# Self attention by strips in fours, with undivided probabilities

## The chip, the cores and the metric

The kernel runs on the 8 cores of one Trainium2 chip. Each core has a TensorE (PE in the profile; its weight loads are PEld), a VectorE (DVE), a ScalarE (ACT), a GpSimd (POOL) and a SyncE (SP) that issues DMAs. The engines run their own instruction streams and wait for each other through semaphores. The metric is the device time in microseconds of the slowest core.

## The reference

Two decoder layers over x of shape (4, 256, 128), float32, 16 heads of 8 dimensions. Each layer is a self attention, a cross attention over a context of 64 tokens and a mixture of 8 experts (2 chosen per token), each followed by a residual sum and a layer norm. The change touches the first self attention:

```
Q = x @ Wq.T + bq;  K = x @ Wk.T + bk;  V = x @ Wv.T + bv        # heads of 8
scores = Q K^T / sqrt(8) + sigmoid(et_gate) * time_bias[pos] + is_gate
attn = softmax(scores, axis=-1)
context = attn @ V      # laid out by (head, batch, token), reshaped to (4, 256, 128)
x = layernorm(x + context @ Wo.T + bo)
```

Through that reshaping one output batch element holds four heads of all four batch elements. The cross attention that follows takes q from x and k, v from the context, adds a bias, and is normed in the same way.

## The kernel before

Two cores share one batch element of the output; rows are worked on in two tiles of 128, q = 0 and 1. For self attention each core computes 16 items, four heads times four batch elements, over 256 queries and 256 keys. Queries and keys lie in 128 rows: a strip of 32 rows for each batch element, and in it four heads of 8 rows. An item is written as step `s` from 0 to 15 and goes through five steps (names as in the order and in the functions):

- `mask`: the query rows of all other items are set to zero in a copy (`QB`), on VectorE for the first three and on GpSimd for thirteen.
- `scores`: two matmuls of that copy, all 128 rows deep, with the keys; each shows as two records for float32.
- `exps`: VectorE adds the bias and takes the minimum of the negated scores (one custom instruction for each half, line 1227, with a read of the accumulator behind it); ScalarE takes the exponential in place and sums it (line 935, with a read of the sum).
- `finish`: VectorE takes the reciprocal of the sums (line 1234) and scales the probabilities (line 1236).
- `turn`: TensorE transposes four blocks of 128 x 128 (line 595), ScalarE copies them out of PSUM (line 921).

After four items `values` multiplies four turned items with value columns that are padded to 32 (`a0_vals`), into four strips of output rows at once, and ScalarE copies the 64 columns out. After eight items `a0_out` is the output projection of tile 0; `add`, `var` and `normed` are the residual sum, the statistics (GpSimd computes the power -0.5) and the norm. The cross attention's steps are called `x0_...`.

The order of steps is one list for all engines; every engine walks it and executes its part of each step, in order. Up to item 8 the list comes from `attention()`, from there to the second layer it is written out by hand in `MIDDLE`. PSUM has 8 banks, taken in turn from small pools (`SCORES`, `TURNS`, `OUTS`, `REST`); taking a bank waits until its last content was read. `BUSY` gives numbers of matmuls that TensorE does only to stay occupied ahead of a step (two records each), `EARLY` such a number before the first pack of inputs.

SyncE issues six packs of inputs (lines 524 to 527): the first three at once, the fourth, fifth and sixth when 4, 8 and 16 items have their exponentials. The first pack holds x and the projection weights, the second the identity and the time bias, the third what the rest of self attention and the first cross attention need, the fourth the first experts, the fifth the second layer's attentions, the sixth the last experts. All matmuls go through a helper at line 543, so that line stands for many steps in the profile.

Of the kernel before, what the change touches and what calls it, by code (L numbers as in the profile page):

```python
# [31 lines left out]
P = 128  # L32
# [22 lines left out]
FIRST_MASKS = 3  # L55
# [21 lines left out]
LATE = {"fourth": 4, "fifth": 8, "sixth": H}  # L77


def attention(kind, items, mask_ahead):  # L80


    rounds = []
    for i in range(-1, items + 3):
        r = []
        if 0 <= i + mask_ahead < items and i + mask_ahead >= FIRST_MASKS:
            r.append(("mask", kind, i + mask_ahead))
        if i + 1 < items:
            r.append(("scores", kind, i + 1))
        if 0 <= i < items:  # L90
            r.append(("exps", kind, i))
        if 0 <= i - 1 < items:
            r.append(("finish", kind, i - 1))
        if 0 <= i - 2 < items:
            r.append(("turn", kind, i - 2))
        if i >= 3 and (i - 3) % G4 == G4 - 1:
            r.append(("values", kind, (i - 3) // G4))
        if r:
            rounds.append(r)
    return rounds  # L100
# [88 lines left out]
scores a0 9, exps a0 8, scores a0 10, turn a0 6, finish a0 7, mask a0 12, exps a0 9, finish a0 8, turn a0 7,  # L189
mask a0 13, scores a0 11, finish a0 9, turn a0 8, exps a0 10, scores a0 12, values a0 1, mask a0 14, exps a0 11,  # L190
turn a0 9, finish a0 10, exps a0 12, mask a0 15, a0_out 0, scores a0 13, finish a0 11, add a0 0, turn a0 10,
scores a0 14, var a0 0, exps a0 13, finish a0 12, turn a0 11, scores a0 15, finish a0 13, exps a0 14, exps a0 15,
turn a0 12, normed a0 0, values a0 2, x0_turn 0, turn a0 13, finish a0 14, finish a0 15, x0_turned 0, turn a0 14,
turn a0 15, values a0 3, x0_query 0, a0_out 1, x0_queried 0, add a0 1, x0_scores 0 0, var a0 1, x0_biased 0 0,
normed a0 1, x0_scores 0 1, x0_turn 1, x0_less 0 0, x0_turned 1, x0_biased 0 1, x0_query 1, x0_exp 0 0, x0_queried 1,
# [20 lines left out]

def first_masks(kind):
    return [("mask", kind, s) for s in range(FIRST_MASKS)]


def order():
    yield ("a0_project",)
# [90 lines left out]

SCORES, TURNS, OUTS, REST = (0, 1, 2), (3, 4), (5,), (6, 7)
YS = (5, 3, 4)
F1_UPS = (0, 1, 2, 7)
D1_TURN, D1_O = (6,), (5,)
# [1305 lines left out]
```

## Time and profile before

| | before |
|---|---|
| time, median of 3 runs | 192.08 us (191.98 to 192.29) |
| profiled execution, its own time | 192.35 us |
| its span, slowest core (7) | 189.7 us |
| spans of the cores | 187.6 to 189.7 us |
| busy: TensorE, its weight loads | 169.2 us (89%), 126.4 us |
| busy: VectorE, ScalarE, GpSimd | 116.3 us (61%), 84.2 us, 46.6 us |
| first reduction of self attention | 11.32 us |
| norm of tile 1 behind self attention | 52.09 us |

Times in the profile count from the start of the span. A row of the timeline gives the start, the duration (of all its records, where it has more than one), the engine, the line, the operation, the written and read names and, in square brackets, how long the engine stood idle before it and for whom it waited. The chain of waits goes from the last instruction back to what released each step. Ends of matmuls are modelled, so the distance between starts says more than a duration.

### The profile page before, as it was taken

How to read it: one execution, taken by the hardware profiler on the slowest of the kernel's cores; microseconds unless marked ns; L12 is line 12 of the kernel's file. 1: busy time of each engine (PE TensorE's matmuls, PEld its weight loads, DVE VectorE, ACT ScalarE, POOL GpSimd, SP SyncE). 2: the span in 40 equal slices, each digit the busy share in tenths (PEclk: the TensorE clock that was granted, in tenths of full speed). 3: DMA queues.
4: the chain of work that ended last, by engine and by line, in shares of the span. 5: the costliest groups of instructions: out<-in, count | busy, mean ns of one | idle time of the engine just before them, and what ended most of it. 6: DMA issues, size and time to landing. Idle time of an engine off the chain costs nothing.

```text
span 189.7 us, 4407 instructions; the slowest of 8 cores (187.6 to 189.7 us)
## 1 busy us (share of the span) xinstructions
PE 169.2 (89%) x1656; PEld 126.4 (67%) x1656; DVE 116.3 (61%) x371; ACT 84.2 (44%) x205; POOL 46.6 (25%) x68
## 2 busy tenths in 40 slices
PE   7869997987979989899799999999988999779991
PEld 7758876866658989799655533442577466468991
DVE  0188999880578357756268975941235688642853
ACT  2146678874043872231400646467501575632320
POOL 8268195100110101249394000000004000014001
PEclk9999999997999999999999999999999999999998
DMA  5800857008950000000000000000000000000000
GB/s 139 260 17 0 253 198 232 0 3 268 312 183 0 5 0 0 0 3 3 0 5 0 0 0 3 2 0 3 2 0 0 3 0 3 0 3 0 2 0 14
DMA packets 1284, 9.11 MB, mean 48 GB/s; under 512 B 240, under 2 KB 496, under 8 KB 752
## 3 DMA queue, kind: packets, MB, share of 16 engines
q1 hardware_dynamic: 1264, 8.84, 14.7%
q8 instruction: 13, 0.21, 0.5%
q14 instruction: 7, 0.06, 0.1%
HBM read 8.77 MB, written 0.07 MB: 47 GB/s over the span
## 4 chain that ended last, share of the span: by engine, by line
PE 55%; DVE 12%; issue 11%; POOL 8%; ACT 7%; DMA 5%; SPq 0%; POOLq 0%; DVEq 0%; ACTq 0%
PE PS L543 44%; DMA of_third<-in_third 5%; PE PS L595 4%; POOL QB L1105 2%; DVE least L1241 2%; PE PS L845 2%; POOL QB L1110 2%; DVE QB L1363 1%; DVE acc L1414 1%; PE PS L757 1%; PE PS L556 1%; PE PS L779 1%; ACT PT L921 1%; DVE x_mx L1366 1%; ACT PR L935 1%
## 5 line engine op out<-in xcount | busy, mean ns | idle before, releaser
L543 PE MATMUL PS<-of_second 128*128 128x128 f32 x202 | 27.4, 283 | 2.2 <-DVEq L1283 1.1
L543 PEld LDWEIGHTS PS<-of_second 128*128 128x128 f32 x202 | 24.7, 195 | 6.1 <-issue 2.5
L1262 DVE TENSOR_REDUCE d_top<-PS 128x2 f32<-128x512 f32 x32 | 20.1, 686 | 5.4 <-PE PS L543 4.8
L1116 POOL TENSOR_TENSOR rstd<-mv,neghalf 128x1 f32<-128x1 f32 x9 | 5.0, 555 | 73.9 <-DVE mv L1305 73.9
L935 ACT ACTIVATE PR<-PR,least 128x256 f32<-128x256 f32 x32 | 16.0, 501 | 8.8 <-DVE least L1227 8.5
L543 PE MATMUL PS<-QB,d_k 32*128 32x512 f32 x64 | 19.4, 631 | 0.3 <-DVE d_top L1262 0.3
L543 PE MATMUL PS<-QB,d_qs 32*128 32x512 f32 x64 | 19.3, 630 | 0.0
L543 PE MATMUL PS<-k_all,QB 128*128 128x256 f32 x64 | 16.4, 387 | 2.2 <-POOL QB L1096 1.4
L983 ACT ACTIVATE PR<-PS 128x512 f32<-128x512 f32 x16 | 9.1, 597 | 14.8 <-PE PS L543 14.5
L543 PEld LDWEIGHTS PS<-k_all,QB 128*128 128x128 f32 x64 | 11.1, 190 | 4.3 <-POOL QB L1096 1.8
L1236 DVE TENSOR_SCALAR PR<-PR,recip 128x256 f32<-128x256 f32 x32 | 13.4, 459 | 0.6
L921 ACT COPY PT<-PS 128x512 f32<-128x512 f32 (+1 forms) x20 | 11.1, 553 | 2.6 <-PE PS L845 1.5
L1227 DVE CUSTOM_DVE_ANT_0 PR<-PS,bias_neg 128x256 f32<-128x256 f32 x32 | 12.0, 417 | 0.1
L1096 POOL TENSOR_SCALAR QB<-q_neg,of_first 128x256 f32<-128x256 f32 x13 | 12.0, 936 | 0.0
L595 PE MATMUL PS<-of_second,PR 128*128 128x128 f32 x64 | 9.8, 276 | 2.3 <-issue 1.2
L1120 POOL TENSOR_TENSOR rstd<-mv,neghalf 128x2 f32<-128x2 f32 x2 | 1.4, 714 | 42.3 <-DVE mv L1320 42.3
L983 ACT ACTIVATE PT<-PS 128x512 f32<-128x512 f32 x16 | 8.6, 614 | 4.8 <-PE PS L543 4.8
L595 PEld LDWEIGHTS PS<-of_second,PR 128*128 128x128 f32 x64 | 7.3, 140 | 5.1 <-issue 4.3
L543 PEld LDWEIGHTS PS<-QB,d_qs 32*128 32x128 f32 x64 | 6.5, 183 | 5.8 <-issue 4.9
L1105 POOL TENSOR_SCALAR QB<-d_k,d_only 128x128 f32<-128x128 f32 x14 | 8.2, 608 | 5.4 <-DVEq L1438 5.4
L543 PEld LDWEIGHTS PS<-QB,d_k 32*128 32x128 f32 x64 | 6.7, 183 | 3.9 <-DVE QB L1269 2.1
L543 PE MATMUL PS<-fT,of_sixth 128*128 128x128 f32 x72 | 9.1, 276 | 0.0
(211 smaller groups left out, 321.2 us busy)
## 6 DMA issues: line engine op xcount, KB each, us to landing
of_sixth<-in_sixth SPq DMA_DIRECT2D x1, 3456.0 KB, 13.7
of_fourth<-in_fourth SPq DMA_DIRECT2D x1, 2056.0 KB, 10.9
of_fifth<-in_fifth SPq DMA_DIRECT2D x1, 1057.0 KB, 6.2
of_third<-in_third SPq DMA_DIRECT2D x1, 1025.0 KB, 9.5
of_first<-in_first SPq DMA_DIRECT2D x1, 586.0 KB, 6.7
of_second<-in_second SPq DMA_DIRECT2D x1, 320.0 KB, 7.5
d_w<-in_fifth SPq DMA_DIRECT2D x16, 4.0 KB
out<-X SPq DMA_DIRECT2D x1, 64.0 KB, 1.6
```

What stands on the lines that cost most here:

```text
L543: return pe.matmul(o, l, r, start=start, stop=stop, skip_group_check=True)
L595: last = pe.transpose(PS[:, i, kt * T + qt * P:kt * T + (qt + 1) * P], probs(s, qt)[:, kt * P:(kt + 1) * P], ident)
L845: last = pe.transpose(PS[:, i, kb * P:(kb + 1) * P], PR[:, s % RING, kb * P:(kb + 1) * P], ident)
L921: act.copy(dst, src(i)).then_inc(banks.free[i], 1)
L935: last = act.activation(probs(s, qt), probs(s, qt), ACT.Exp, scale=-1.0, bias=least[:, s, qt, 0:1], accum_out=sums[:, s, qt, 0:1])
L983: act.activation(d1_probs(g, kt, i), PS[:, k, :], ACT.Exp).then_inc(banks.free[k], 1)
L1096: pool.tensor_scalar(QB[:, s, :], q_neg[:, 0, :], mask[:, m:m + 1], None, ALU.mult).then_inc(masked_p, 1)
L1105: last = pool.tensor_scalar(d1_km[:, g, j, q * P:(q + 1) * P], d1_k[:, g, q * P:(q + 1) * P], d1_only[:, j:j + 1], None, ALU.mult)
L1116: pool.tensor_tensor(rstd[:, q:q + 1], mv[:, q, 1:2], neghalf[:, :], ALU.pow).then_inc(rstd_new, 1)
L1227: last = dve.tensor_tensor_reduce(out=probs(s, qt), in0=PS[:, i, qt * T:(qt + 1) * T], in1=bias_neg[:, qt, :], scale=1.0, scalar=HIGHEST, ...
L1236: last = dve.tensor_scalar(probs(s, qt), probs(s, qt), recip[:, s, qt, 0:1], None, ALU.mult)
L1262: dve.tensor_reduce(d1_top[:, g % 2, qt, :, at:at + 1].rearrange("p j w -> p (j w)"), PS[:, k, :].rearrange("p (j t) -> p j t", j=2), AX.X ...
```

## The change

What changes, in the order in which the kernel runs:

- SyncE issues the third pack only when the second has arrived, the fourth when four items have their exponentials, the fifth and the sixth when tile 1 has its norm behind self attention (`x_new`).
- Warm-up before the first pack falls from 16 to 10 matmuls; 4 such matmuls (`LATER`) come ahead of the values' projection, 3 ahead of block 4.
- VectorE makes the row sums of the mask (`d1_only`, in the first pack) and the gates' small steps ahead of the query. A mask now keeps one head in all four strips, so there are four of them: the first on VectorE, three on GpSimd, ahead of its wait for the third pack.
- `a0_four` makes the scores of four items: eight matmuls, each 32 rows deep, each strip into a bank of its own.
- Probabilities are not divided. ScalarE's exponentials have no sum; `finish` is gone. `a0_output` multiplies the turned probabilities twice, with columns of ones (`a0_ones`) into 64 more columns and with the values; `a0_taken` on VectorE takes the reciprocal of the first and multiplies.
- Copies of turned blocks go to VectorE for even items and to ScalarE for odd ones.
- The order is `a0_cycle(g)`: scores of group g + 1, then the four turned blocks of group g, with the output of group g - 1 between them.
- In the hand-written order behind it the last blocks, outputs, norm steps and the cross attention's first steps are set anew.
- The scale of the cross attention's query moves to its keys. Two accumulating matmuls of the first experts swap their order.

```diff
-LATE = {"fourth": 4, "fifth": 8, "sixth": H}
+LATE = ("fourth", "fifth", "sixth")
+def a0_cycle(g):
+    h = G4 * (g + 1)
+    steps = [("a0_block", h - 4), ("a0_block", h - 3), ("a0_copy", h - 4), ("a0_copy", h - 3)]
+    steps.insert(0, ("a0_four", g + 1))
+    if g > 0:
+        steps.append(("a0_output", g - 1))
+    steps += [("a0_block", h - 2), ("a0_block", h - 1)]
+    steps += [(name, h + n) for n in range(G4 - 1) for name in ("a0_least", "a0_exp")]
+    steps += [("a0_least", h + G4 - 1), ("a0_copy", h - 2), ("a0_copy", h - 1)]
+    if g > 0:
+        steps.append(("a0_taken", g - 1))
+    return steps + [("a0_exp", h + G4 - 1)]
...
+a0_block 12, a0_block 13, a0_copy 12, a0_copy 13, a0_out 0, add a0 0, var a0 0, x0_context, a0_output 2, a0_block 14,
+normed a0 0, a0_copy 14, x0_turn 0, x0_turned 0, a0_block 15, a0_taken 2, x0_query 0, a0_copy 15, x0_queried 0, x0_scores 0 0,
+x0_biased 0 0, x0_less 0 0, x0_exp 0 0, a0_output 3, a0_taken 3, x0_scores 0 1, a0_out 1, x0_biased 0 1, add a0 1,
+x0_probs 0 0, x0_placed 0 0, var a0 1, x0_less 0 1, normed a0 1, x0_exp 0 1, x0_turn 1, x0_turned 1, x0_query 1,
...
     yield ("a0_project",)
-    yield from first_masks("a0")
     yield ("a0_bias",)
+    yield ("a0_four", 0)
+    yield ("a0_values",)
+    for s in range(G4):
+        yield ("a0_least", s)
+        yield ("a0_exp", s)
+    yield ("a0_valued",)
+    for g in range(G4 - 1):
+        yield from a0_cycle(g)
     yield from middle()
...
+A0_SCORES, A0_TURNS, A0_REST, X0_KV = (0, 1, 2, 7), (3, 4, 6), (6,), (0,)
-EARLY = 16
+EARLY = 10
+LATER = 4
...
             for p in PACKS:
-                if p in LATE:
-                    sp.wait_ge(exp_new, LATE[p])
+                if p == "third":
+                    sp.wait_ge(arrived["second"], N_IN)
+                if p == LATE[0]:
+                    sp.wait_ge(exp_new, G4)
+                elif p in LATE:
+                    sp.wait_ge(x_new, X_NEW[("a0", 1)])
...
+            def a0_four(g):
+                if g == 0:
+                    banks.await_read(pe, "a0_k")
+                    pe.wait_ge(masked, 1)
+                else:
+                    pe.wait_ge(masked_p, g)
+                places = []
                 for tt in range(QT):
+                    for b in range(B):
+                        if tt == 0:
+                            places.append(banks.take(pe, ("a0_s", G4 * g + b), A0_SCORES))
+                        rows = slice(STRIP * b, STRIP * (b + 1))
+                        last = mm(PS[:, places[b], tt * T:(tt + 1) * T], QB[rows, g, tt * P:(tt + 1) * P],
+                                  k_all[rows, 0, :])
+                        if tt == QT - 1:
+                            last.then_inc(banks.full[places[b]], 1)
...
+            def a0_output(g):
...
+                for o, vals in ((n, None), (0, a0_vals)):
+                    for r in range(RS):
+                        places = slice(PADV - HD * r, PADV - HD * r + STRIP)
+                        for kt in reversed(range(QT)):
+                            for j in range(G4):
+                                s = G4 * g + j
+                                last = mm(PS[STRIP * j:STRIP * (j + 1), i, o:o + n],
+                                          a0_ones[:, places] if vals is None else vals[:, kt, s, places],
+                                          PT[:, s % RING, kt * T + r * n:kt * T + (r + 1) * n],
+                                          r == 0 and kt == QT - 1, r == RS - 1 and kt == 0)
                 last.then_inc(banks.full[i], 1)
...
-            def finish(kind, s):
-                dve.wait_ge(exp_new, s + 1)
-                link(dve.reciprocal(recip[:, s, :, 0], sums[:, s, :, 0]))
-                for qt in range(QT):
-                    last = dve.tensor_scalar(probs(s, qt), probs(s, qt), recip[:, s, qt, 0:1], None, ALU.mult)
-                last.then_inc(probs_new, 1)
+            def a0_taken(g):
+                n = US * AS
+                i = banks.await_full(dve, ("a0_y", g))
+                link(dve.reciprocal(a0_r[:, g % 2, :], PS[:, i, n:2 * n]))
+                dve.tensor_tensor(a0_heads[:, g // 2, :, g % 2, :], PS[:, i, 0:n].rearrange("p (u a) -> p u a", a=AS),
+                                  a0_r[:, g % 2, :].rearrange("p (u a) -> p u a", a=AS), ALU.mult).then_inc(banks.free[i], 1)
```

## Rows read from the trace of the kernel before

**Rows 1.** Span and mean granted TensorE clock of two cores.
```profile
core 6: 189.5 us, clock 0.991
...
core 7: 189.7 us, clock 0.987
```

**Rows 2.** Stretches of core 7: length, busy by engine, clock, DMA share, GB/s.
```profile
44.00:48.00 4.00, 2.96 (x70) 2.77 (x70) 0.00 (x0) 0.94 (x3) 0.00 (x0) 0.60 1.02 339
...
152.00:156.00 4.00, 3.84 (x33) 2.55 (x33) 3.50 (x9) 3.07 (x8) 0.00 (x0) 1.00 0.00 0
```

**Rows 3.** Timeline of core 7: start, duration, engine, line, operation, [idle before, releaser].
```profile
45.09 1.94 PE L543 MATMUL PS<-PT,a_vals 128*32 128x64 f32 x64 [1.04 <-ACT PT L921]
...
52.09 0.34 DVE L1309 TENSOR_SCALAR X<-y,mv,rstd 128x128 f32<-128x128 f32 x1
...
55.07 0.35 DVE L1355 TENSOR_SCALAR x_q<-PS,of_third 128x128 f32<-128x128 f32 x1 [0.48 <-PE PS L543]
...
60.80 0.68 DVE L1371 TENSOR_TENSOR QB<-QB,x_mx 128x512 f32<-128x512 f32 x1
...
64.50 0.37 DVE L1427 TENSOR_TENSOR lam<-of_fifth 128x8 f32<-128x8 f32 x2
```

**Rows 4.** Timeline of core 6, the same steps.
```profile
44.97 1.10 PE L543 MATMUL PS<-PT,a_vals 128*32 128x64 f32 x64 [1.04 <-ACT PT L921]
...
50.54 0.34 DVE L1309 TENSOR_SCALAR X<-y,mv,rstd 128x128 f32<-128x128 f32 x1
```

**Rows 5.** Timeline of core 7, two heads of self attention.
```profile
27.23 0.41 DVE L1227 CUSTOM_DVE_ANT_0 PR<-PS,bias_neg 128x256 f32<-128x256 f32 x1
...
28.03 0.51 ACT L935 ACTIVATE PR<-PR,least 128x256 f32<-128x256 f32 x1 [0.27 <-DVE least L1227]
...
29.06 0.41 DVE L1227 CUSTOM_DVE_ANT_0 PR<-PS,bias_neg 128x256 f32<-128x256 f32 x1
```

**Rows 6.** Chain of waits, self attention: start, duration, work.
```profile
27.94 0.44 PE PS L595 x4
...
29.86 0.86 PE PS L543 x4
```

**Rows 7.** DMA issues: KB each and us to landing.
```profile
of_first<-in_first SPq DMA_DIRECT2D x1, 586.0 KB, 6.7
...
of_third<-in_third SPq DMA_DIRECT2D x1, 1025.0 KB, 9.5
...
of_fourth<-in_fourth SPq DMA_DIRECT2D x1, 2056.0 KB, 10.9
...
of_fifth<-in_fifth SPq DMA_DIRECT2D x1, 1057.0 KB, 6.2
```

**Rows 8.** Timeline of core 7, from the warm-up to the first reduction.
```profile
1.05 6.79 PE L543 MATMUL PS<-plain 128*128 128x128 f32 x32 [1.05 <-DVE plain L1178]
...
8.56 0.48 DVE L1183 TENSOR_SCALAR q_neg<-PS,of_first 128x256 f32<-128x256 f32 x1 [7.53 <-PE PS L543]
...
9.19 0.88 DVE L1219 TENSOR_SCALAR QB<-q_neg,of_first 128x256 f32<-128x256 f32 x3
...
11.32 0.42 DVE L1227 CUSTOM_DVE_ANT_0 PR<-PS,bias_neg 128x256 f32<-128x256 f32 x1
```

**Rows 9.** Costliest groups of the page: busy and mean ns, idle before.
```profile
L1096 POOL TENSOR_SCALAR QB<-q_neg,of_first 128x256 f32<-128x256 f32 x13 | 12.0, 936 | 0.0
```

**Rows 10.** Timeline of core 7, second cross attention.
```profile
152.35 0.82 PE L543 MATMUL PS<-QB 32*128 32x319 f32 x8
...
154.79 1.48 DVE L1254 COPY PT<-PS 128x384 f32<-128x384 f32 x3
```

**Rows 11.** Timeline of core 7, TensorE in self attention.
```profile
16.89 1.87 PE L543 MATMUL PS<-of_first 128*128 128x32 f32 x16
...
39.41 1.10 PE L543 MATMUL PS<-PT,a_vals 128*32 128x64 f32 x64
...
40.44 0.71 PE L543 MATMUL PS<-of_second 128*128 128x128 f32 x4
```

## What I predicted, blind

> **What bounds the kernel now.** I read the cores first, then the granted clock by stretches, then the timeline of the self attention, then the chain of waits. The profiled execution took 192.35 us: 189.7 of span on core 7 and 2.65 around it; the median of the runs is 192.08, 0.27 less, and the sum below starts from 192.35. Core 7 ends last and core 6 only 0.2 us before it [rows 1]. They lose time in different places. On core 7 the clock was at 0.60 on average between 44 and 48 us [rows 2], and the first-layer tile 1 comes out of its norm at 52.09 there [rows 3] against 50.54 on core 6 [rows 4], so about 1.55 of core 7's span is that fall. Core 6 loses as much later. I therefore take core 6's end as what stays if core 7's fall goes: 192.15, and compare steps before 52 us with core 7's.
>
> In self attention (9.7 to 52 us) VectorE sets the pace. One head's period is 29.06 - 27.23 = 1.83 us [rows 5]: two reductions, a reciprocal and two scalings of the probabilities. ScalarE's exponentials (0.51 with the read of the sum) run beside it. TensorE is nearly as full: on the chain a score step is 0.86 and a turned block 0.44 when work stands behind it [rows 6], which with a quarter of the values (1.03 a group) is 1.56 a head. So both engines must be relieved for the stage to shrink; the diff does that.
>
> **Part 1, the start.** The third pack (1025 KB) now waits until the second has landed. Fourth and fifth packs, each alone in the queue, give 10.9 us for 2056 KB and 6.2 for 1057 [rows 7]: 4.7 us per 1000 KB and 1.2 fixed. By that all three early packs (1931 KB) take 10.3 us, and the third did land at 1.65 + 9.5 = 11.15. The first took 6.7, by the same line the time of 1170 KB: it shared with about half of what was queued behind it. With the second pack alone behind it (half of 320 KB) it would take 4.7, a gain of 2.0; bounds 1.2 (all of the second ahead) and 2.7 (nothing shared), and 0 if the start is limited elsewhere. I take 1.7, since the shorter warm-up (20 records instead of 32 in 6.79 us [rows 8]) ends only near 5.3 us.
> Next, from the projections to the first reduction: before, the query at 8.56, three masks from 9.19 (0.88 together), five small steps and the bias, first reduction at 11.32 [rows 8]. Now the small steps run while TensorE projects, one mask (0.35) follows the query: the four strips start at about 9.45, end 1.1 later, and the reduction starts at 10.6: 0.7 earlier. The bias is covered by the strips. GpSimd's thirteen masks of 0.94 [rows 9] become three, which lie ahead of its later memsets and its wait for the third pack; they are ready 2 us before their strips. First reduction: 11.32 - 1.7 - 0.7 = 8.9.
>
> **Part 2, the cycle.** The nearest thing to the new cycle is the second cross attention: four strips of 319 columns in 0.82 us, four reductions, copies of 0.49 for 384 columns [rows 10]. For 2 x 256 columns a strip I scale by columns: the score step's 0.86 is four records of 256 columns, 0.84 ns a column and record; 512 - 319 = 193 columns more, in two records, are 0.3, so about 1.1 alone and 0.95 with work behind. Bounds are 0.87 (the columns alone) and 4 x 0.86 = 3.4 if strips did not run side by side, against which the 0.82 stands: 319 columns four times over, one behind another, would be 2.1. A copy of 512 columns is 0.62 to 0.66. ScalarE's two exponentials lose the read of the sum: at most the 0.51 of before, at least 0.41, the duration of VectorE's pass over the same 256 columns; I take 0.43.
> VectorE's path through one cycle: rest of the strips 0.7 to 0.95 (three of four start before the last reduction ends), one block 0.44, hand-offs 0.3, copy 0.62, four reductions 4 x 0.69 = 2.77 (each half starts 0.35 behind the other in these rows; its 0.41 is the upper bound, 3.3): 4.9 a group where 4 x 1.83 = 7.3 stood. TensorE in the same time: strips 0.95, four blocks 1.75, output 2.0 (twice the values of 1.10 alone, 1.03 to the next start [rows 11]): 4.7, so it has 0.2 to spare. ScalarE: 8 x 0.43 + 2 x 0.56 = 4.6 (5.1 at most).
> Step by step: first four reductions end at 8.9 + 2.8 = 11.7; meanwhile 8 fill records (0.11 each, as in the block's 0.44 for four; 0.9) and the value projection (1.87 [rows 11]) hold TensorE until 11.6. Strips 1 and block 0 give 13.1, copy 0 13.9, reductions 16.7. Cycle 1 has six fill records more (0.7): 22.2. Cycle 2: 27.1. Before, the last reduction ended at about 40.8: 13.7 earlier.
>
> **Part 3, the tail, where part of it goes back.** TensorE now has more left after the last reduction. Blocks 12 and 13 end at 28.25 (13 waits for copy 10's bank), output projection 0 1.0, context 0.45, group 2's output 2.0, block 14, the first tile's turn with its fills 0.75, block 15: 33.35. Query 0.8, its bias 0.35 and hand-offs, scores 1.0: 35.8; group 3's output 2.0, scores 1.0, output projection 1: 39.85. VectorE is then in the bias and maximum of those scores until 40.5; add 0.3, statistics 0.55, one subtraction of 0.7 that covers GpSimd's power, norm 0.35: tile 1 ready at 42.4, where core 7 without its fall had 52.43 - 1.55 = 50.9. Gain so far 8.5. Tile 1's turn, copy, six fills, query and bias end at 44.3, where 55.42 stood (2.98 after the norm; 1.9 now, since two VectorE steps of tile 0 are already done). From there to the last subtraction of tile 1 the order is as before, 60.80 - 55.42 = 5.4 [rows 3]: 49.7 against 60.80 - 1.55 = 59.25, a gain of 9.55. Behind it nothing is changed but the order of two accumulating matmuls and one small reduction; I carry the gain to the end.
> I take 1.2 off. The sum uses lengths with work behind them; a block alone lasts 0.16 longer than its step on the chain, and each group has two more changes between full-array and strip work, eight in all: 8 x 0.15. Bounds of this term: 0 and 3.5 (third rival).
> The Trainium skill (TensorEngine Tiling (Array Packing), section Key Properties) says that a change of tiling mode drains TensorE. The trace shows no separate drain: values of 1.10 us are followed after 1.03 by full-array work [rows 11], an overlap of 0.07. Without any such drain the sum would be 1.2 us lower.
>
> 192.15 - (9.55 - 1.2) = 183.8 us.
>
> The fifth and sixth packs move from heads 8 and 16 to the end of tile 1's norm (42.4). The first reader is a VectorE step at 64.50 [rows 3], now near 54.5. Alone the fifth takes 6.2 (48.6); sharing with an equal amount of the sixth, 2114 KB, 11.1 (53.5). It arrives in time, with 1 us to spare at worst unless more is shared. Queued behind that step on VectorE stand the masks of the next attention and the router's choice, so lateness would show at once.
>
> **Rivals.**
> *The first pack is not earlier* (limited by the memory that eight cores share, not by what is queued): 183.8 + 1.7 = 185.5. For it: the rate at the start is no better than later. Against: it landed later than its size explains. 0.12.
> *TensorE becomes the bound*: strips 1.15, blocks 0.60, output 2.2 make 5.75 a cycle; three cycles give 0.85 x 3 = 2.5 and the tail about 1.0, less the 1.2 already taken: 186.1. For it: it had only 0.2 to spare. Against: the 0.44 steps on the chain. 0.12.
> *The fifth pack comes late*, because the sixth's 3456 KB share more than evenly: each us beyond 54.5 is a us; landing at 57 gives 186.3. It takes the whole gain only at 63. 0.06.
> *Slower: the clock.* In the first cycle TensorE has only strips to do while VectorE works through a group, some 1.8 us mostly idle. On core 7 TensorE stood idle 1.04 us ahead of the values, and they took 1.94 instead of 1.10 [rows 3]; core 6 had the same gap and kept its clock [rows 4]. One such fall costs 1.5 (185.3, in the range). If the lower level held for the stage's TensorE work (three cycles of 4.7 and some 7 of the tail, 21 us), the end would be near 204; from 8.4 us of path work at the lower level on, the change is no gain. Against: in the second cross attention, with the same pattern, the granted clock was 1.00 [rows 2]. 0.04.
> The forecast itself: 0.66, own range 182.0 to 185.6 (first pack 0 to 2.7, switches 0 to 2.5).
>
> **Numbers.** Range 181.2 to 187.2: below, no drains, 2.7 at the start and no fall on any core; above, the first three rivals. Differences under 0.2% can't be told from none here. Slower: the clock (0.04) and a very late fifth pack (0.01); same: 0.02; faster: 0.93.
>
> **What would show it.** First pack landing near 5.7 us, first reduction near 8.9; four strips near 1.0 us and a period of reductions near 4.9; outputs of 128 records near 2.0; TensorE's idle time before strips in cycle 0 only; tile 1's norm near 42.4, and the same distance as before from there on but 1.1. Wrong if strips of one group run one behind another, if VectorE waits for the fifth pack, or if the granted clock is at the lower level before 40 us.

## The result, and the profile of the changed kernel

The changed kernel takes 185.08 us in the profiled execution, against 192.35 for the profiled execution of before. The median of its four runs is 186.88, but two of them (188.09 and 196.56) had a die with longer spans at a lower clock, and all ratios here are taken over runs without that. The ratio to before is 0.9644 (95% interval 0.9607 to 0.968). In two later sets it was 0.9714 (0.9628 to 0.9801) and 0.9735 (0.9677 to 0.9793). I had forecast 183.8, a ratio of 0.956, which none of the three intervals reaches.

Cores first, as in [rows 1]: span and granted clock.

```profile
core 0: 181.7 us, clock 0.997
...
core 5: 183.1 us, clock 0.988
```

Core 5 ends last. Of the 7.27 us between the two profiled executions, 6.6 are span (189.7 to 183.1), and 0.67 lies around it (2.65 before, 1.98 now). Core 0, whose clock held through this stage in both, goes from 187.8 to 181.7: 6.1.

Timeline of VectorE on core 0, the steps of [rows 3, 5, 8].

```profile
9.16 0.42 DVE L1219 CUSTOM_DVE_ANT_0 PR<-PS,bias_neg 128x256 f32<-128x256 f32 x1 [0.95 <-PE PS L537]
...
13.81 0.69 DVE L1229 COPY PT<-PS 128x512 f32<-128x512 f32 x1 [1.37 <-PE PS L597]
...
19.77 0.69 DVE L1229 COPY PT<-PS 128x512 f32<-128x512 f32 x1 [1.92 <-PE PS L597]
...
25.09 0.69 DVE L1229 COPY PT<-PS 128x512 f32<-128x512 f32 x1 [0.55 <-PE PS L597]
...
28.11 0.42 DVE L1219 CUSTOM_DVE_ANT_0 PR<-PS,bias_neg 128x256 f32<-128x256 f32 x1
...
45.09 0.34 DVE L1308 TENSOR_SCALAR X<-y,mv,rstd 128x128 f32<-128x128 f32 x1 [0.45 <-POOL rstd L1115]
...
52.55 0.68 DVE L1369 TENSOR_TENSOR QB<-QB,x_mx 128x512 f32<-128x512 f32 x1
```

The idle time in brackets ahead of the three copies is what VectorE waits for in each cycle: 1.37, 1.92 and 0.55, always for TensorE's block. From the first reduction (9.16) to the end of the last (28.11 + 0.42 = 28.53) are 19.37; below I call this D. From there to tile 1's norm (45.09) are 16.56; I call this T. The last subtraction starts at 52.55, against 58.83 on core 0 before: 6.28 earlier.

TensorE on core 0.

```profile
7.91 1.15 PE L537 MATMUL PS<-k_all,QB 32*128 32x256 f32 x16 [0.76 <-DVE QB L1189]
8.98 1.16 PE L537 MATMUL PS<-plain 128*128 128x128 f32 x8
...
18.37 0.94 PE L537 MATMUL PS<-of_second 128*128 128x128 f32 x6
19.14 1.04 PE L597 MATMUL PS<-of_second,PR 128*128 128x128 f32 x8
20.11 1.10 PE L537 MATMUL PS<-PT,a_ones 128*32 128x64 f32 x64
21.02 1.08 PE L537 MATMUL PS<-PT,a_vals 128*32 128x64 f32 x64
22.03 1.09 PE L597 MATMUL PS<-of_second,PR 128*128 128x128 f32 x8
23.05 1.34 PE L537 MATMUL PS<-k_all,QB 32*128 32x256 f32 x16
24.33 1.09 PE L597 MATMUL PS<-of_second,PR 128*128 128x128 f32 x8
...
32.68 0.85 PE L537 MATMUL PS<-PT,a_vals 128*32 128x64 f32 x47
34.19 0.44 PE L537 MATMUL PS<-PT,a_vals 128*32 128x64 f32 x17 [0.66 <-issue]
```

From start to start, two blocks take 0.97 to 1.02, the two halves of an output 0.91 and 1.01, a group's strips 1.28. That is 1.28 + 2 x 1.02 + 1.92 = 5.24 a cycle, where I had 4.7. In the 1.28 is a wait for the last bank: the first group's strips, with all banks free, take 1.07 to the next start (7.91 to 8.98), so TensorE's work alone is 5.03. The last row is something else: 47 of 64 value records of the third output are done, TensorE stands for 0.66, and no other engine is named.

On core 5 the same steps come out of another clock. First the stretches (length, busy by engine, granted clock, DMA share, GB/s), as [rows 2], then its timeline.

```profile
18.00:20.00 2.00, 2.00 (x10) 1.67 (x9) 0.00 (x0) 0.97 (x3) 0.00 (x0) 0.60 0.86 337
20.00:22.00 2.00, 2.00 (x32) 1.67 (x34) 1.17 (x4) 0.32 (x1) 0.00 (x0) 0.55 0.79 337
```

```profile
18.33 1.61 PE L537 MATMUL PS<-of_second 128*128 128x128 f32 x6
19.73 1.91 PE L597 MATMUL PS<-of_second,PR 128*128 128x128 f32 x8
```

The six fill records take 1.61 where core 0 took 0.94, the blocks 1.91 where it took 1.04: the lower of the two clock levels (1.2 GHz), in a stretch that follows 3 us of strips at the pace of VectorE's reductions. The cores that kept their clock had the same strips before it, so what decides is not shown. D is 20.75 on cores 4, 5 and 6, which all show this, and 19.36 on cores 0, 1, 2 and 7. So one fall costs 1.39, and cores 5 and 6, the last of this execution, both have one. The time gained without it would be smaller: core 2, with no fall, ends 0.6 before core 5. Core 3 has no fall and D 20.24; it stood for 0.79 in the first output.

### The profile page after: what moved, and what is told of

It reads as the page before. It is cut to its first block, busy times and chain, and to the rows that moved or that the text cites. A ratio compares the mean times of both kernels' runs of the same rounds, so it can differ in the third digit from the quotient of the medians.

```text
span 183.0 us, 4825 instructions; the slowest of 8 cores (181.7 to 183.1 us)
## 1 busy us (share of the span) xinstructions
PE 163.4 (89%) x1914; PEld 121.5 (66%) x1914; DVE 110.4 (60%) x336; ACT 76.0 (42%) x161; POOL 37.6 (21%) x61
## 4 chain that ended last, share of the span: by engine, by line
PE 54%; DVE 17%; issue 13%; POOL 7%; ACT 4%; DMA 3%; POOLq 0%; DVEq 0%; ACTq 0%
PE PS L537 43%; PE PS L597 3%; DMA of_first<-in_first 3%; DVE least L1240 3%; POOL QB L1104 3%; PE PS L850 2%; POOL QB L1109 2%; PE PS L550 2%; DVE QB L1361 2%; DVE acc L1412 1%; PE PS L762 1%; PE PS L784 1%; DVE x_mx L1364 1%; POOL rstd L1115 1%; DVE PR L1219 1%
## 5 line engine op out<-in xcount | busy, mean ns | idle before, releaser
L537 PE MATMUL PS<-of_second 128*128 128x128 f32 x208 | 28.1, 282 | 1.1 <-DVEq L1282 1.1
L537 PEld LDWEIGHTS PS<-of_second 128*128 128x128 f32 x208 | 25.6, 195 | 4.1 <-issue 2.7
L537 PE MATMUL PS<-QB,d_k 32*128 32x512 f32 x64 | 18.9, 631 | 0.3 <-DVE d_top L1261 0.3
L940 ACT ACTIVATE PR<-PR,least 128x256 f32<-128x256 f32 x32 | 13.5, 496 | 3.1 <-DVE least L1219 3.1
L1219 DVE CUSTOM_DVE_ANT_0 PR<-PS,bias_neg 128x256 f32<-128x256 f32 x32 | 11.3, 420 | 0.9 <-PE PS L537 0.9
L597 PE MATMUL PS<-of_second,PR 128*128 128x128 f32 x64 | 9.6, 297 | 0.4 <-DVE PT L1229 0.4
L926 ACT COPY PT<-PS 128x512 f32<-128x512 f32 (+1 forms) x12 | 6.5, 544 | 6.6 <-PE PS L597 4.6
L1229 DVE COPY PT<-PS 128x512 f32<-128x512 f32 x8 | 5.5, 689 | 5.8 <-PE PS L597 5.7
L537 PEld LDWEIGHTS PS<-fT,of_sixth 128*128 128x128 f32 x72 | 8.5, 192 | 0.0
L850 PE MATMUL PS<-of_second,PR 128*128 128x128 f32 x48 | 7.7, 286 | 0.8 <-DVE QB L1245 0.6
L1240 DVE TENSOR_REDUCE least<-PS 128x1 f32<-128x319 f32 x16 | 6.7, 482 | 2.7 <-PE PS L537 2.7
```

The costliest lines, as they stand in the source:

```text
L537: return pe.matmul(o, l, r, start=start, stop=stop, skip_group_check=True)
L597: last = pe.transpose(PS[:, i, kt * T + qt * P:kt * T + (qt + 1) * P], probs(s, qt)[:, kt * P:(kt + 1) * P], ident)
L850: last = pe.transpose(PS[:, i, kb * P:(kb + 1) * P], PR[:, s % RING, kb * P:(kb + 1) * P], ident)
L926: act.copy(dst, src(i)).then_inc(banks.free[i], 1)
L940: last = act.activation(probs(s, qt), probs(s, qt), ACT.Exp, scale=-1.0, bias=least[:, s, qt, 0:1])
L1219: last = dve.tensor_tensor_reduce(out=probs(s, qt), in0=PS[:, i, qt * T:(qt + 1) * T], in1=bias_neg[:, qt, :], scale=1.0, scalar=HIGHEST, ...
```

## The experiments

D and T are read from the profiled execution of each kernel, core by core. Since the time is that of the slowest of eight cores, each of which loses something now and then, D on the cores that lost nothing tells more than the time, and it repeats to 0.02.

**Strips item by item.** The five of eight score matmuls that are left behind a group's last reduction were my suspect.

```diff
-                for tt in range(QT):
-                    for b in range(B):
+                for b in range(B):
+                    for tt in range(QT):
```

> The strips of a group are made item by item (both halves of one item, then the next) instead of first halves of all four, then second halves. Theory A (the strips left over after a group's last reduction are the mis-sized term: five of eight matmuls are left, 1.2 us): only two are left, about 0.5; in cycle 1 the copy ahead of the reductions starts 0.6 earlier, in cycle 2 nothing is gained, since TensorE comes to the strips only as the last reduction ends; last reduction start 0.6 earlier, time 0.5 to 0.6 lower. Theory B (strips run side by side only because the four neighbours differ in their rows): item by item two neighbours share rows and run one behind another, a group of strips takes 2.0 to 2.8 instead of 1.3, and the last reduction starts 1 to 3 later.

Neither came. D is 19.36 on cores 0, 1 and 7, and the wait ahead of the second copy is the old one to the hundredth (core 0):

```profile
19.68 0.69 DVE L1229 COPY PT<-PS 128x512 f32<-128x512 f32 x1 [1.92 <-PE PS L597]
```

The reason that fits: the last item's bank comes free only when its reduction ends, and then its own two matmuls, four records of 256 columns, run one behind the other in either order, 0.86 by [rows 6]. The other items' records run beside them. The work behind the strips starts 1.12 after the last reduction's end in both kernels; the 0.7 of my sum was below what the last item alone needs. The ratio to before is 0.9766 (0.9695 to 0.9836); in the profiled execution five cores lost time at the lower clock or in the first output.

**No fill ahead of block 4.**

```diff
-BUSY = {("a0_block", 4): 3, ("x0_turn", 0): 2,
+BUSY = {("x0_turn", 0): 2,
```

> Without the six fill records ahead of block 4. Theory A (the fill is on the path: TensorE does nothing else there, and VectorE waits): on a core whose clock holds the last reduction starts 0.77 earlier, time 0.5 to 0.8 lower. Theory B (the fill keeps the clock up): more than three cores, or the same ones for longer, show a granted clock below 0.9 in 16 to 24 us, the slowest core loses 1.0 or more there, time 0 to 1 higher. In either case the 0.66 us in which TensorE stands in the middle of the third output, for no wait that the trace shows, moves with the place in the code if it comes from the instructions (again after 47 of 64 records of group 2), and with the time if it comes from outside.

Theory A holds for the cycles: D falls to 18.65 and 18.64 on cores 2 and 7, 0.72 less, so the fill was on the path. Theory B's falls did not come: from 16 to 24 us the clock fell on cores 0 and 3 only (it fell at other times on cores 1, 2, 3 and 5). Cores 1, 4, 5 and 6 stood for 0.92 to 2.83 in the first output. The time did not fall either: 189.57 and 190.66, where the changed kernel took 186.36 to 189.12 in the same set. T shows why, at 17.8 to 18.4 instead of 16.6 to 17.1. On core 7:

```profile
31.84 0.95 PE L537 MATMUL PS<-PT,a_vals 128*32 128x64 f32 x53
33.38 0.41 PE L537 MATMUL PS<-PT,a_vals 128*32 128x64 f32 x11 [0.58 <-issue]
...
38.62 0.62 PE L537 MATMUL PS<-PT,a_vals 128*32 128x64 f32 x29
40.20 0.75 PE L537 MATMUL PS<-PT,a_vals 128*32 128x64 f32 x35 [0.97 <-issue]
```

The stop in the third output is now behind 53 records instead of 47. Six records are gone from the program ahead of it: the stop stays at the same place in the stream of instructions, not at the same work. And a second one has appeared in the fourth output, on all eight cores.

**One output without the ones.** Left out: the division by the sums (no ones, no reciprocal; what VectorE takes is a copy).

```diff
-                for o, vals in ((n, None), (0, a0_vals)):
+                for o, vals in ((0, a0_vals),):
...
-                link(dve.reciprocal(a0_r[:, g % 2, :], PS[:, i, n:2 * n]))
+                dve.tensor_copy(...)
```

> The output with the values alone: no 64 records with columns of ones, no reciprocal, and what VectorE takes is a copy; so the division by the sums is left out. Theory A (in the cycles strips, block and copy behind the last reduction set the pace; in the tail TensorE does): last reduction start within 0.2 of the changed kernel's; tile 1 normed 2 x 0.91 for two outputs and 2 x 0.5 for the reciprocal earlier, 2.8 together, and the end 2.3 to 2.8 lower, near 182.7. Theory B (TensorE sets the cycle's pace too): the second cycle falls from 5.3 to 4.6 to 4.9, so the last reduction starts 0.4 to 0.7 earlier, and the end is 3.2 or more lower.

Theory A for the cycles: D is 19.35 or 19.36 on cores 3, 4, 6 and 7 although TensorE has 0.91 less to do in a group. So in the cycles the way from the last reduction over strips, block and copy to the next reduction sets the pace, and TensorE's load is just below it. In the tail neither number holds: T is 15.21 on seven cores, 1.35 to 1.7 less instead of 2.8. The ratio is 0.9689 (0.9623 to 0.9755), which can't be told from the changed kernel's 0.9714 in the set. On no core does TensorE stand in an output any more, so the stop of 0.66 or more in the third output went with the records. Part of the gain is lost at once to a wait that the ones had covered (core 3):

```profile
34.09 0.33 PE L550 MATMUL PS<-of_second,X 128*128 128x128 f32 x1 [1.09 <-DVE X L1307]
```

It is the norm of tile 0, which takes 2.03 here and in the changed kernel. There it was hidden. Engines VectorE and GpSimd, changed kernel, core 0:

```profile
32.90 2.03 DVE L1308 TENSOR_SCALAR X<-y,mv,rstd 128x128 f32<-128x128 f32 x1
32.94 1.90 POOL L1095 TENSOR_TENSOR x_kb<-x_k,of_first 128x1024 f32<-128x1024 f32 x1
```

The same instruction takes 0.34 at 45.09, where GpSimd is idle.

**Fill between the strips instead of behind them.**

```diff
-BUSY = {("a0_block", 4): 3, ("x0_turn", 0): 2,
+BUSY = {("x0_turn", 0): 2,
...
+                            for _ in range(2 if g == 2 and b < B - 1 else 0):
+                                mm(PS[:, places[b], 0:P], ident, ident)
```

> The six fill records ahead of block 4 are taken out, and twelve are put between the strips of group 2 instead, four behind the wait for each of the first three banks, where TensorE waits for VectorE's reductions. On a core whose clock holds both theories expect the last reduction's end 0.7 earlier against the first reduction (18.65 instead of 19.36), as without any fill. Theory A (the clock falls in 16 to 24 us because TensorE does little work in 15.3 to 18.3 us): no core shows a clock below 0.9 there, so no core loses the 1.39 that two or three cores lost in each run so far. Theory B (the fall comes from the rest of the group, or by chance): two or three cores fall again and lose 1.4. In both a core can lose 0.6 to 2.8 in the first output, where TensorE stands for no wait.

Theory A for the clock: on no core does it fall between 14 and 24 us. But D is 19.82, not 18.65: the fill now makes TensorE late at the strips, which costs more than it did behind them. And three cores stand in the first output, core 4 for longest:

```profile
23.19 1.05 PE L537 MATMUL PS<-PT,a_vals 128*32 128x64 f32 x58 [1.68 <-issue]
```

The ratio, 0.966 (0.9592 to 0.9728), can't be told from the changed kernel's in the other sets. One run cannot show that the fall never comes back; in the changed kernel's third run the granted clock fell on no core in that stretch either.

**The fourth pack later.** What are the stops? The page counts a queue of packets for instructions. Changed kernel, then before (packets, MB, share of 16 engines):

```profile
q8 instruction: 16, 0.26, 0.6%
```

```profile
q8 instruction: 13, 0.21, 0.5%
```

Each packet is 16 KB. The kernel before has 13 of them on every core, the changed kernel 15 or 16, and the one without the ones 13 or 14. On core 0 one moved near 31.8 us, 2.4 ahead of the end of the stop. If that is the cause, a pack beside it must stretch the stop.

```diff
                 if p == LATE[0]:
-                    sp.wait_ge(exp_new, G4)
+                    sp.wait_ge(exp_new, H)
```

> The fourth pack is issued when sixteen items have their exponentials (near 29 us) instead of four (14 us); its first reader is at 57 us. Theory A (TensorE's stops in the middle of an output are fetches of 16 KB of instructions, and a fetch beside a pack takes longer): no core stops in the first output (12 of 64 value records done) any more, where three to five of eight cores stood 0.6 to 2.8 in three of the runs so far; the stop in the third output, at 32 to 34 us, is now beside the pack and grows from 0.66 to 1.2 to 1.0 to 3 on several cores; so the last reduction is at 19.36 or, with a fall of the clock, 20.75 behind the first on all cores, and the norm of tile 1 up to 2 later behind it. Theory B (the stops have nothing to do with the packs): the first output's stop stays on some cores, the third's stays at 0.6 to 1.2.

Theory A, and by far more than I had put on it. No core stands in the first output; the third output's stop is 3.95 to 6.45 on all eight. Core 0, TensorE and then the DMA queues and issues from 28 to 42 us:

```profile
32.52 0.85 PE L537 MATMUL PS<-PT,a_vals 128*32 128x64 f32 x47
39.24 0.69 PE L537 MATMUL PS<-PT,a_vals 128*32 128x64 f32 x17 [5.87 <-issue]
```

```profile
q8 instruction: 1, 0.02, 0.8%
...
of_fourth<-in_fourth SPq DMA_DIRECT2D x1, 2056.0 KB, 10.4
```

It is the same record, the 48th, in the same output. The packet moves between 36.0 and 36.5 us here and between 31.5 and 32.0 in the changed kernel: it is some 4.5 later, and the restart 5.05. So the stop does depend on the pack. That TensorE waits for that packet is what fits best; no row names it. What follows runs at the lower clock (17 records in 0.69 instead of 0.44). T is 21.6 to 23.9, and the ratio to before 0.9977 (0.9935 to 1.0019): the whole gain of the change is gone by moving a transfer that nobody waits for. D is 19.36 on seven cores, with the fall of the clock on core 4 alone, and that without any pack beside it, so a fall needs no pack.

The Trainium skill (Runtime: NRT & Kernel Launch, section Instruction fetch mechanics) says of the end of a block of instructions: "The cost of crossing a 16 KiB boundary is one DMA tail-bump, mostly hidden." The trace agrees on the 16 KB; that it is hidden does not hold here if the stop is such a fetch, with 0.66 to 1.3 alone and 3.95 to 6.45 beside a pack.

**Two blocks ahead of the scores.** This turns round an order of the change, in which each group's scores come ahead of the turned blocks of the group in front.

```diff
-    steps.insert(0, ("a0_four", g + 1))
+    steps.insert(2, ("a0_four", g + 1))
```

> Two of a group's turned blocks are put ahead of the scores of the group behind, so their copies run while the strips are made. On a core whose clock holds: Theory A (behind a group's last reduction stand strips, one block and a copy, 2.4 to 2.6 us a cycle, and the order of the change is what puts block and copy there): cycles 0 and 1 get 0.5 to 1.2 shorter each, the last reduction ends 17.3 to 18.4 behind the first instead of 19.36. Theory B (TensorE is full, its blocks come out of the time for the strips): the strips start a block or two later, and the last reduction ends 19.2 to 20.5 behind the first.

> Two turned blocks ahead of the next scores, once more and with more rounds. If the 1.13 that the cycles lost on cores without a clock fall are real (last reduction 18.24 behind the first instead of 19.36), the time is 1.0 to 2.0 below the changed kernel's of this set; if the first run's times came from fewer clock falls by chance, it is within 0.5 of it.

Theory A. D is 18.24 in the first run (six cores at 18.21 to 18.25) and 18.23 to 18.25 on all eight in the second, 1.12 less. The ratio is 0.9519 (0.943 to 0.9607) and then 0.9535 (0.9485 to 0.9585), against 0.9735 (0.9677 to 0.9793) for the changed kernel in the second set:

> The changed kernel a third time, as the measure for the other three of this set. Every theory: ratio to the kernel before 0.964 to 0.971; on a core whose clock holds and that doesn't stop in the first output, the last reduction ends 19.36 behind the first.

That run had the expected D on cores 0, 2, 4 and 6, and a ratio just above what I had written. Between the two kernels of the second set lie 0.020 of 192.84, or 3.9 us, and D explains 1.12 of them, so the upper end of my 1.0 to 2.0 was passed. Fewer cores that lose time on the way (below) would explain the rest; no run separates it. VectorE and, in the second fence, TensorE of the kernel with the blocks ahead, core 5:

```profile
13.73 0.42 DVE L1219 CUSTOM_DVE_ANT_0 PR<-PS,bias_neg 128x256 f32<-128x256 f32 x1 [0.80 <-PE PS L537]
...
19.09 0.42 DVE L1219 CUSTOM_DVE_ANT_0 PR<-PS,bias_neg 128x256 f32<-128x256 f32 x1 [1.32 <-PE PS L537]
...
24.45 0.42 DVE L1219 CUSTOM_DVE_ANT_0 PR<-PS,bias_neg 128x256 f32<-128x256 f32 x1 [0.59 <-PE PS L537]
```

```profile
17.23 0.66 PE L597 MATMUL PS<-of_second,PR 128*128 128x128 f32 x4 [1.08 <-DVE PT L1229]
17.82 1.15 PE L537 MATMUL PS<-k_all,QB 32*128 32x256 f32 x16
```

VectorE now waits for strips (0.80, 1.32, 0.59) instead of blocks (1.37, 1.92, 0.55), and its copy runs while they are made. What is left of cycle 1 is in the second fence: block 5 waits 1.08 for a bank that VectorE empties behind its reductions, and the strips stand behind it. In the 16 core records of these two runs two clocks fell before 60 us, on cores 1 and 2 of the first, whose projections had waited 1.55 and 1.25 for the first pack (D 22.51 and 18.87). None stood in the first output.

**The third pack at once, the long warm-up back.**

```diff
-EARLY = 10
+EARLY = 16
...
-                if p == "third":
-                    sp.wait_ge(arrived["second"], N_IN)
```

> The third pack is issued at once again and the warm-up is back at 16 matmuls; all else as changed. Theory A (as forecast: the first pack lands 1.7 earlier because the third is held back): first reduction at 10.5 to 11.0 instead of 9.2. Theory B (the small steps moved off the query's path and the one mask give the most): first reduction at 9.2 to 9.8. Behind the first reduction nothing changes in either, and the end moves by as much.

Between the two theories: the first reduction is at 9.34 to 10.74, median 10.15, against 9.1 over the changed kernel's cores and 10.9 over those of before. But the reason is not the one that I gave. Core 0 of this kernel (timeline of TensorE, then the issue and its time to landing), and core 5 of the changed one:

```profile
1.06 6.06 PE L535 MATMUL PS<-plain 128*128 128x128 f32 x32 [1.06 <-DVE plain L1175]
7.04 1.07 PE L535 MATMUL PS<-of_first 128*32 128x256 f32 x16
```

```profile
of_first<-in_first SPq DMA_DIRECT2D x1, 586.0 KB, 4.0
```

```profile
6.03 1.07 PE L537 MATMUL PS<-of_first 128*32 128x256 f32 x16 [0.73 <-DMA of_first<-in_first]
```

With the third pack behind it at once, the first landed after 3.8 to 6.4 on the eight cores (median 4.5); with the third held back 3.7 to 5.7 (4.45); before, 3.7 to 6.7 (4.9). The projections at 7.04 waited for no transfer: they follow the 32 warm-up records. So it is the shorter warm-up that gives the time, up to the landing of the pack: on cores 1, 2, 5 and 6 of the changed kernel the projections wait 0.50 to 0.84 for it. Its price shows on cores where the pack is late. Core 3 of the changed kernel's second run:

```profile
6.72 1.07 PE L537 MATMUL PS<-of_first 128*32 128x256 f32 x16 [1.36 <-DMA of_first<-in_first]
8.56 2.09 PE L537 MATMUL PS<-k_all,QB 32*128 32x256 f32 x16 [0.77 <-DVE QB L1189]
```

Strips of 2.09 instead of 1.15: the clock is at 0.53 from 8 to 12 us and at 0.50 to 20, D is 22.96, and this core sets that run's end. Core 3 of the third run is the same case, with one difference:

```profile
8.98 2.09 PE L537 MATMUL PS<-k_all,QB 32*128 32x256 f32 x16 [0.59 <-ACT k_all L935]
```

Its D is 22.94 and it ends last, but its granted clock is recorded as 1.00 throughout, so the lengths of the records say more here than the clock's. With the long warm-up no core's strips were slow at the start, but on seven of eight cores the clock fell between 16 and 24 us (D 20.7 to 22.4), and the ratio is 0.9716 (0.9649 to 0.9783). Why so many, I can't say. In this kernel the stop of the third output stands behind 35 records on all cores, not 47: twelve warm-up records more are ahead of it, and the place in the stream is again the same.

The changed kernel's second run itself had been put beside the first set:

> The changed kernel itself, beside the experiments on one chip. Every theory: ratio to the kernel before 0.964, within 0.004. On a core whose clock holds, first reduction 9.2, last reduction starts near 28.1 to 28.5, tile 0 of the cross attention normed near 55.5. If the clock fall of cores 4, 5 and 6 at 16 to 24 us belongs to the kernel, some cores show it again; if it was chance, none does.

The falls came again: cores 0, 2 and 6 at D 20.76, others than in the first run.

**A block inside the third output.** If the stop waits for a transfer, work moved ahead of it is free.

```diff
                 for o, vals in ((n, None), (0, a0_vals)):
+                    if g == 2 and vals is not None:
+                        a0_block(14, True)
```

> Turned block 14 is put between the two halves of the third output (64 records with ones, 64 with values) instead of behind it: the same instructions, four of them earlier. Theory A (the stop after 47 value records waits for 16 KB of instructions to arrive, at a time that the block doesn't move): the block's 0.5 are worked off ahead of the stop, which shrinks from 0.66 to 1.2 to 0.15 to 0.7 and moves to 43 value records done (21 left instead of 17); tile 1 normed 0.5 earlier behind the last reduction. Theory B (the place costs a fixed time, as a branch or a table would): the stop keeps 0.66 or more and the norm stays where it is.

The place moved and the stop shrank as theory A has it (21 left, 0 to 0.28). The gain did not come: T is 17.3 to 17.85, longer than without the move, and the ratio is 0.9796 (0.9725 to 0.9867). Core 7:

```profile
32.82 1.26 PE L537 MATMUL PS<-PT,a_vals 128*32 128x64 f32 x64
...
38.50 0.51 PE L537 MATMUL PS<-PT,a_vals 128*32 128x64 f32 x23
40.07 0.77 PE L537 MATMUL PS<-PT,a_vals 128*32 128x64 f32 x41 [1.06 <-issue]
```

A stop of 0.79 to 1.33 now stands in the fourth output on all cores, as without the fill. It looks as if the instructions came at a rate, so that who is early at one block of them waits at the next; that is not shown. What starts a fetch I could not read from the traces.

**All together.** One block ahead of the scores, scores item by item, block 14 inside the output, tile 0's norm ahead of GpSimd's product, 12 instead of 16 fill records ahead of the first experts' turn.

```diff
-    steps.insert(0, ("a0_four", g + 1))
+    steps.insert(1, ("a0_four", g + 1))
```

> One turned block ahead of the next scores instead of two, scores item by item, block 14 between the halves of the third output, tile 0's norm ahead of the GpSimd step that slows it, and 12 instead of 16 fill records ahead of the first experts' turn. Theory A (in the order with two blocks ahead the scores of cycle 1 stand 0.9 behind block 5, which waits for a bank, and then TensorE's 5.3 a cycle is the bound): last reduction 17.3 to 17.6 behind the first; the stop in the third output 0.15 to 0.7; time 1.0 to 1.5 below that with two blocks ahead. Theory B (TensorE's work is the bound throughout): last reduction 18.2 or more behind the first, and only the stop and the fills give, 0.5 to 0.9.

D is 16.3 on cores 0, 1, 2 and 4, another 1.94 less and more than expected: with one block ahead VectorE doesn't wait between 12.20 and 19.36 us, and then 0.37. Tile 0's norm takes 0.34 or 0.35 now, instead of 2.03. But T is 17.4 to 18.4. Core 4:

```profile
12.20 0.42 DVE L1223 CUSTOM_DVE_ANT_0 PR<-PS,bias_neg 128x256 f32<-128x256 f32 x1 [0.37 <-PE PS L537]
...
19.36 0.69 DVE L1233 COPY PT<-PS 128x512 f32<-128x512 f32 x1 [0.37 <-PE PS L599]
```

```profile
36.78 0.78 PE L537 MATMUL PS<-PT,a_vals 128*32 128x64 f32 x41 [1.06 <-issue]
```

T is longer by about 1, so more than half of the 1.94 is lost again, with a stop of 0.79 to 1.06 in the fourth output on all cores. The ratio is 0.9553 (0.9512 to 0.9593), level with two blocks ahead (0.9535), and both beat the kernel before and the changed one.

## Why the prediction was right or wrong, step by step

The direction, the places and most lengths held; 183.8 was 1.28 too low for the profiled execution. The last subtraction on core 0 is at 52.55, where my sum had 49.7, or 50.9 with the 1.2 taken off. By terms, in us gained up to there (forecast against core 7 without its fall, measured on core 0). On core 0 of before the first reduction starts at 10.75, the last ends at 40.26, tile 1's norm starts at 50.13 and the last subtraction at 58.83.

| term | forecast | measured |
|---|---|---|
| first reduction earlier | 2.42 | 1.59 |
| D shorter | 11.27 | 10.14 |
| T longer | -5.20 | -6.69 |
| norm to last subtraction shorter | 1.06 | 1.24 |
| sum | 9.55 | 6.28 |

Part of the hit is luck. Less the 2.65 around it, my 183.8 means a span of 181.15, and the slowest core took 183.1, so by spans I was 1.95 too low; the 0.67 that fell away around the span was in no step of mine. The 1.2 taken off and the 1.7 at the start also helped for other reasons than mine, as told below. What the undivided probabilities and the strips each give of the 10.14 was not separated by a run: that both were needed is argued from the lengths of the steps.

*What bounds the kernel.* Right: with fewer VectorE steps the stage shrank from 1.83 x 4 = 7.3 a group to 5.3 to 6. Incomplete in the trace of before: TensorE stood 0.86 for no engine there too, on every core, and I passed over it. Core 0:

```profile
28.70 0.63 PE L595 MATMUL PS<-of_second,PR 128*128 128x128 f32 x4 [0.86 <-issue]
```

*Part 1, the start.* The size was near, the reason wrong. "It shared with about half of what was queued behind it" fell: the pack lands about as before. The 32 warm-up records of [rows 8] were the bound, as their end at 7.84 (1.05 + 6.79) beside the projections that follow without a wait on core 7 should have told me. The warm-up gives 1.05 (10.15 to 9.1), the small steps and the one mask 0.75 (0.7 forecast); my 1.7 came from core 7, whose pack was the latest of eight. The rival that the first pack is not earlier was therefore true as a statement, and cost the 0.50 to 0.84 for which four of the eight cores wait for it.

*Part 2, the cycle.* The term "rest of the strips 0.7 to 0.95" measured 1.12, and strips 1.28 in this order (1.07 to the next start with all banks free) instead of 0.95. TensorE has 5.03 of work in a cycle, or 5.24 with the wait for a bank, not 4.7. The cycles came out at 5.25, 5.96 and 5.32 for 5.0, 5.5 and 4.9, and D is 1.17 longer than my 18.2. Outputs (1.92 for 2.0), copies (0.61 to the next start for 0.62), reductions (2.76 for 2.8) and the exponentials without sum (0.41 from start to start) were hits. The rival "TensorE becomes the bound" did not come in the cycles: its load lies close under the path, and the run without the ones shows that taking 0.91 off it gains nothing there.

*Part 3, the tail.* 14.95 forecast, 16.56 measured on core 0: 0.44 for the reciprocal (0.55 for 64 columns) and its links ahead of the first output projection, 0.2 for the context, 0.66 and 0.13 in the third output, 0.42 ahead of the second projection, the rest small with both signs. Behind the norm it was as forecast, 7.46 for 7.65. The gain of 6.64 that tile 0 has at its cross attention's norm shrinks to 6.28 behind it, since 16 fill records end 0.5 after the norm where they ended 0.14 after it.

*The 1.2 taken off.* Needed, but not for what I wrote. The first 64 records of an output are followed by more strip work after 0.91, the second 64 by full-array blocks after 1.01, so such a change costs 0.10 at most, and the 1.03 that I had taken for half an output already held it. The Trainium skill (TensorEngine Tiling (Array Packing), section Key Properties) says that a change of tiling mode drains TensorE. More than that 0.10 the trace does not show of it. What ate the 1.2 is the strips' rest, the reciprocal and the stops.

*The clock.* Named with its place (the first cycles' strips) and its price (1.5, measured 1.39), and priced as unlikely. It came there on three of eight cores in the first run, on three in the second and on none in the third. Behind a late first pack, core 3 of the second run and core 3 of the third worked at the lower pace from the start, and core 1 of the third for its first strips. Taking the slowest core's end as "what stays" when another core's fall goes was the error behind it: of eight cores one is nearly always hit.

*Packs.* The fifth pack was in time: the VectorE step that reads it starts at 55.90 on core 0 right behind the norm. That a pack's place in time can hold up TensorE's stream of instructions was in no rival, and it is the largest single effect that the runs showed.

## What to carry to other kernels

Count the instructions of a step beside its time: more small matmuls mean more blocks of 16 KB of instructions (13 before, 15 or 16 now), and a large transfer that is moved to lie beside such a stretch can cost more than the work saved. Ahead of the first use of a transfer, look whether the step in front of it shows a wait for it at all, on every core and not only on the latest. On eight cores forecast the slowest of them: a small loss that hits one core in four belongs in the time, not in a rival of 0.04.

## What the runs showed of the hardware

- In the changed kernel TensorE stands at a fixed place of its instruction stream, 0.66 to 1.3 us with no pack in flight and, with the fourth pack moved, 3.95 to 6.45 beside its 2056 KB; a packet of 16 KB on the instruction queue moves about 2.4 ahead of the restart on core 0 of the former. The place moves by 6 or 12 records when 6 or 12 records ahead of it go or come.
- A VectorE instruction over 128 x 128 takes 2.03 instead of 0.34 while GpSimd multiplies 128 x 1024, and 0.34 again when it is put ahead of that product.
- Four matmuls 32 rows deep on four strips run side by side in either order: 16 records of 256 columns in 1.15 to 1.17 us, with all banks free.
- At a granted clock of 0.50 to 0.53 the same strips take 2.09 and the 16 records of the values' projection, 1.87 otherwise, 3.46 (core 3, second run of the changed kernel). The same lengths came once with the granted clock recorded as 1.00 (core 3, third run).
